# Slice sums of a graph and slice-attention kernel as one-pass products of split operands, one step later, and rows laid out by partition

## What was changed

Slots 0 to 13 sum their slices by one-pass matmuls on F32R operands. GpSimd rounds x1n to rowH and forms the rest rowL (item 9), and rounds two tiles of sw at a time to swH (items 28 and 31); VectorE forms swL (item 31, and item 4 of the next step). TensorE sums rowL swH + rowH swL + rowH swH for two tiles at item 1 and for two at item 6 of the next step; the tail behind the last step makes those of slot 13. Slots 14 and 15 keep the fp32 matmuls. The rows of a slot are laid out four to a partition, for x, adj, x1, sw and out. A small tile (heads) moves to make room.

```diff
+ROWS_SPLIT = 9
+ROUNDS = (28, 31)
+LOWER = (31, 4)
+SPLIT_SLICES = (1, 6)
...
-        adj_v = adj.rearrange("(s a p) (q j) -> s q p a j", a=TA, p=P, j=STEP)
+        adj_v = adj.rearrange("(s p a) (q j) -> s q p a j", a=TA, p=P, j=STEP)
...
+            def split_rows(e):
+                wait_pool(s_x1n, e + 1)
+                wait_pool(s_sl, PAIR * e + 1)
+                pool.tensor_copy(rowH[:, :, :], x1n[:, :, :]).then_inc(s_rw, 1)
+                wait_pool(s_rw, 2 * e + 1)
+                pool.tensor_tensor(rowL[:, :, :], x1n[:, :, :], rowH[:, :, :].bitcast(F32), ALU.subtract).then_inc(s_rw, 1)
+
+            def round_weights(e, a):
+                wait_pool(s_sw, TA * e + PAIR * a + PAIR)
+                wait_pool(s_sl, PAIR * e + a + 1)
+                pool.tensor_copy(swH[:, :, :], sw[:, PAIR * a:PAIR * a + PAIR, :]).then_inc(s_swH, 1)
...
-                    wait_pool(s_st, e)
+                    if general:
+                        wait_pool(s_st, e)
+                    else:
+                        wait_pool(s_swL, PAIR * e)
...
+            def split_slices(e, p):
+                pe.wait_ge(s_rw, 2 * e + 2)
+                pe.wait_ge(s_swL, PAIR * e + p + 1)
+                for i in range(PAIR):
+                    a = PAIR * p + i
+                    mm(pST[:, :], rowL[:, a, :], swH[:, i, :], start=False, stop=False)
+                    mm(pST[:, :], rowH[:, a, :], swL[:, i, :], start=False, stop=False)
+                    last = mm(pST[:, :], rowH[:, a, :], swH[:, i, :], start=False, stop=False)
+                last.then_inc(s_sl, 1)
...
-                        if behind > 1 and n < NG - 1:
+                        if behind > 2 and n in SPLIT_SLICES:
+                            split_slices(s - 3, SPLIT_SLICES.index(n))
+                        if behind > 1:
                             second(s - 2, n, s)
...
-                        if behind > 1 and n == NG - 1:
-                            second(s - 2, n, s)
...
+                split_slices(d - 1, 0)
                 aggregate(e)
                 turn_x1n(d)
                 turns(2)
                 logits(d, 0, e)
+                split_slices(d - 1, 1)
...
+                def lower_weights(self, a):
+                    dve.wait_ge(s_swH, PAIR * self.e + a + 1)
+                    tts(swL[:, :, :], sw[:, PAIR * a:PAIR * a + PAIR, :], swH[:, :, :].bitcast(F32), ALU.subtract)\
+                        .then_inc(s_swL, 1)
...
                         if second:
                             b.at(n)
+                        if second > 1 and n == LOWER[1]:
+                            Second(s - 3).lower_weights(1)
```

More of the change, by code:

```diff
@@ L155, in gnn_ffn @@
         xin = sb("xin", [P, TA, D])
+        over = ExitStack()
+        rowH = sb("rowH", [P, TA, D], F32R, over)
+        over.close()
         hp = sb("hp", [P, TA, D])
@@ L212, in gnn_ffn @@
         gs.close()
+        split = ExitStack()
+        sb("below_split", [P, 16384], F32, split)
+        swH = sb("swH", [P, PAIR, H * G], F32R, split)
+        swL = sb("swL", [P, PAIR, H * G], F32R, split)
+        rowL = sb("rowL", [P, TA, D], F32R, split)
+        split.close()
         top = ExitStack()
-        sb("below_top", [P, 18552], F32, top)
+        sb("below_top", [P, 18944], F32, top)
         fc = sb("fc", [P, DI], F32, top)
-        heads = sb("heads", [P, DI], F32, top)
         cw = sb("cw", [P, 6, 3], F32, top)
@@ L288, in gnn_ffn @@
         fcx = ab(G)
-        yT = z6(KC)
-        yq = z6(KC)
+        heads = ab(DI)
+        yT = heads[:, 0:KC * G].rearrange("p (a b) -> p a b", a=KC)
+        yq = heads[:, KC * G:DI].rearrange("p (a b) -> p a b", a=KC)
         rms = ab(G)
@@ L407, in gnn_ffn @@
         s_st = sem("st_product")
+        s_rw = sem("x1n_rows_split")
+        s_swH = sem("swH_ready")
+        s_swL = sem("swL_ready")
+        s_sl = sem("split_slices_done")
         s_zero = sem("zeroes_made")
@@ L482, in gnn_ffn @@
         block = ctx.enter_context(nc.Block())
-        x_v = x.rearrange("(s a p) d -> s p a d", a=TA, p=P)
+        x_v = x.rearrange("(s p a) d -> s p a d", a=TA, p=P)
         xp_v = x.rearrange("(s c p t) d -> s p c t d", c=TA // 2, p=P, t=2)
-        adj_v = adj.rearrange("(s a p) (q j) -> s q p a j", a=TA, p=P, j=STEP)
-        x1_v = x1_d.rearrange("(s a p) d -> s p a d", a=TA, p=P)
-        sw_v = sw_d.rearrange("(s a p) g -> s p a g", a=TA, p=P)
-        out_v = out.rearrange("(s a p) d -> s p a d", a=TA, p=P)
+        adj_v = adj.rearrange("(s p a) (q j) -> s q p a j", a=TA, p=P, j=STEP)
+        x1_v = x1_d.rearrange("(s p a) d -> s p a d", a=TA, p=P)
+        sw_v = sw_d.rearrange("(s p a) g -> s p a g", a=TA, p=P)
+        out_v = out.rearrange("(s p a) d -> s p a d", a=TA, p=P)
         def wait(eng, s, v):
@@ L701, in keep_factor, with slice_weights @@
                 pool.tensor_copy(dst, c4[:, R_F, :]).then_inc(s_pl, 1)
-            def slice_weights(e, a):
+            def split_rows(e):
[8 more added lines that the diff above has]
+                pool.tensor_copy(swH[:, :, :], sw[:, PAIR * a:PAIR * a + PAIR, :]).then_inc(s_swH, 1)
+            def slice_weights(e, a, general=False):
                 sw = slice_buffer(e)
@@ L719, in first, with second @@
                     sigmoid_roots(e)
-            def second(e, n):
+            def second(e, n, general=False):
                 if n == 3:
@@ L725, in second @@
                     keep_factor(e)
+                if n == ROWS_SPLIT and not general:
+                    split_rows(e)
                 if n in WEIGHTS:
-                    slice_weights(e, WEIGHTS.index(n))
+                    slice_weights(e, WEIGHTS.index(n), general)
+                if n in ROUNDS and not general:
+                    round_weights(e, ROUNDS.index(n))
             def prepare_mixer():
@@ L802, in _ @@
                     for n in range(NG):
-                        second(e, n)
+                        second(e, n, True)
                 prepare_mixer()
@@ L1221, in zero_slices @@
                 pe.wait_ge(s_wc, 1)
-                mm(pST[:, :], zeros[:, :], WcH[:, :].bitcast(F32), start=True, stop=False)
+                mm(pST[:, :], zeros[:, :], WcH[:, :].bitcast(F32), start=True, stop=False).then_inc(s_sl, 1)
             def slices(e, a):
@@ L1233, in slices @@
                 if a == TA - 1:
-                    last.then_inc(s_st, 2 if closes else 1)
+                    last.then_inc(s_st, NSB if closes else 1)
+            def split_slices(e, p):
[7 more added lines that the diff above has]
+                last.then_inc(s_sl, 1)
             def first(e, n):
@@ L1238, in first, with second @@
                     aggregate(e)
-            def second(e, n, sums):
+            def second(e, n, sums, general=False):
                 if n == 9:
@@ L1244, in second @@
                     logits(e, LOGITS.index(n), sums)
-                for a in range(TA):
-                    if n == SLICES[a]:
-                        slices(e, a)
+                if general:
+                    for a in range(TA):
+                        if n == SLICES[a]:
+                            slices(e, a)
             pe.wait_ge(s_flag, 1)
@@ L1279, in _ @@
                 stream(1, 1, False)
-                with pe.Fori(2, NSB - 1) as s:
-                    stream(s, 2, False)
-                stream(NSB - 1, 2, True)
+                stream(2, 2, False)
+                with pe.Fori(3, NSB - 1) as s:
+                    stream(s, 3, False)
+                stream(NSB - 1, 3, True)
                 d, e = NSB - 2, NSB - 1
@@ L1331, in _ @@
                     for n in range(NG):
-                        second(s, n, s + 1)
+                        second(s, n, s + 1, True)
                 for k in range(TAIL_ITEMS):
@@ L1704, in _, with __init__ @@
             class Second:
-                def __init__(self, e):
-                    self.e, self.link = e, Chain(che2, e, CHAIN_B)
+                def __init__(self, e, general=False):
+                    self.e, self.link, self.general = e, Chain(che2, e, CHAIN_B), general
                 def sinh(self):
@@ L1744, in layernorm @@
                     x1n = normed(self.e)
-                    if x1n is not x1n_late:
+                    if self.general:
                         wait(dve, s_st, self.e)
+                    elif x1n is not x1n_late:
+                        wait(dve, s_rw, 2 * self.e)
                     for a in range(TA):
@@ L1789, in at @@
                         self.logits(MAXIMA.index(n))
+                    if n == LOWER[0] and not self.general:
+                        self.lower_weights(0)
                     if n in SUMS:
@@ L1833, in stream @@
                             b.at(n)
+                        if second > 1 and n == LOWER[1]:
+                            Second(s - 3).lower_weights(1)
                         a.at(n)
[L1835 to L1838, removed]
+                stream(1, 0, False)
```

(7 more changed lines are left out.)

## The program it belongs to

```python
# x1: rows after the graph layer and its residual, 8192 x 128
x1n = (x1 - mean(x1)) / sqrt(var(x1) + 1e-5)
xm  = (x1n @ W_x.T + b_x)                              # 8 heads of 64
sw  = softmax((xm @ W_slice.T + b_slice) / temp, -1)   # N x (8*64) slice weights
st  = einsum('bhnc,bhng->bhgc', fx, sw) / (sw.sum(2) + 1e-05)
```

## The kernel as it stood

| what | value |
|---|---|
| median of 3 runs | 963.5 us |
| profiled execution | 963.93 us, its span 962.2 us |
| PE busy | 905.0 us (94%) |
| DVE busy | 703.2 us (72%) |
| ACT busy | 696.0 us (72%) |
| POOL busy | 205.6 us (21%) |
| 200 to 780 us | 393 GB/s, granted TensorE clock 1.00 |
| packets | 128840, 326.04 MB |

### One profiled run, no edit

The page is one execution under the profiler, slowest core; times in us unless marked ns, Lnnn a source line. Parts: engine busy times, 40 slices in busy tenths (PEclk is TensorE's granted clock), DMA queues, the critical chain, the costliest instruction groups (busy, mean ns, idle before and its releaser), DMA issues.

```text
span 962.2 us, 18549 instructions
## 1 busy us (share of the span) xinstructions
PE 905.0 (94%) x5953; PEld 704.8 (73%) x5953; DVE 703.2 (73%) x1441; ACT 696.0 (72%) x1156; POOL 205.6 (21%) x152
## 2 busy tenths in 40 slices
PE   6769999999999999999999999999999997789998
PEld 6647677777777777767677767677777775568998
DVE  5989466878787868696969696968787877536334
ACT  4358698878788888888888888887879796543320
POOL 0063001222131313131313040404031324200000
PEclk9869999999999999999999999999999999879999
DMA  6858999999999999999999999999999974176844
GB/s 198 353 206 339 409 403 408 375 401 386 404 387 405 388 401 386 404 385 409 380 408 383 410 382 410 381 409 384 406 385 404 388 246 154 45 246 204 252 121 110
DMA packets 128840, 326.04 MB, mean 339 GB/s; under 512 B 7816, under 2 KB 46088, under 8 KB 128800
## 3 DMA queue, kind: packets, MB, share of 16 engines
q1 hardware_dynamic: 103984, 301.41, 82.0%
q10 hardware_dynamic: 24816, 24.12, 7.2%
HBM read 301.39 MB, written 24.12 MB: 338 GB/s over the span
## 4 chain that ended last, share of the span: by engine, by line
PE 69%; DVE 19%; issue 6%; ACT 3%; DMA 2%; POOL 1%; ACTq 0%; DVEq 0%; SPq 0%; POOLq 0%
PE acc L1071 38%; PE pair L1071 12%; PE tp L1154 9%; PE pST L1071 5%; DVE mask L1530 4%; DVE r L1765 3%; PE tp L1215 2%; DVE lg L1767 2%; ACT adjT L938 2%; DVE r L1774 2%; PE tp L1444 1%; DVE vst L1489 1%; DMA swl<-slice_weights_scratch 1%; DVE xst L1483 1%; DMA xs<-in_x_dram 1%
## 5 line engine op out<-in xcount | busy, mean ns | idle before, releaser
L938 ACT ACTIVATE adjT<-tp 128x1024 fp32r<-128x1024 uint8 x512 | 493.4, 1034 | 79.9 <-PE acc L1071 51.2
L1071 PE MATMUL acc<-adjT,ghi 128*128 128x512 f32 x1024 | 432.1, 422 | 14.5 <-ACT adjT L938 10.5
L1071 PE MATMUL acc<-adjT,glo 128*128 128x512 f32 x1024 | 402.5, 393 | 0.0
L1530 DVE TENSOR_SCALAR mask<-adj 128x2048 uint8<-128x2048 int32 x256 | 337.1, 1327 | 57.1 <-PE tp L1154 55.2
L1071 PEld LDWEIGHTS acc<-adjT,ghi 128*128 128x128 f32 x1024 | 193.3, 189 | 65.0 <-ACT adjT L938 23.0
L1071 PEld LDWEIGHTS acc<-adjT,glo 128*128 128x128 f32 x1024 | 193.8, 189 | 35.8 <-issue 3.6
L1154 PEld LDWEIGHTS tp<-identb,mask 128*128 128x128 bf16 x2048 | 117.4, 98 | 74.7 <-issue 62.2
L1154 PE MATMUL tp<-identb,mask 128*128 128x128 bf16 x2048 | 159.7, 221 | 2.1 <-DVE flag L1620 2.1
L711 POOL TENSOR_TENSOR sw<-es,r 128x1024 f32<-128x1024 f32 x29 | 76.5, 2640 | 170.4 <-DVE r L1776 170.4
L683 POOL TENSOR_TENSOR c<-c,expo 128x8 f32<-128x8 f32 x16 | 26.3, 1641 | 268.8 <-ACT c L856 268.8
L1765 DVE TENSOR_REDUCE r<-pair 128x16 f32<-128x1024 f32 x29 | 35.4, 1220 | 50.7 <-PE pair L1071 50.7
(11 more groups left out here) (349 smaller groups left out, 988.7 us busy)
## 6 DMA issues: line engine op xcount, KB each, us to landing
adj<-in_adj_dram SPq DMA_DIRECT2D x128, 2048.0 KB, 11.3
slice_weights_scratch<-sw ACTq DMA_DIRECT2D x15, 1024.0 KB, 12.3
swl<-slice_weights_scratch SPq DMA_DIRECT2D x11, 1024.0 KB, 5.9
xs<-in_x_dram SPq DMA_DIRECT2D x16, 256.0 KB, 6.5
xin<-in_x_dram ACTq DMA_DIRECT2D x16, 256.0 KB, 14.7
x_scratch<-x ACTq DMA_DIRECT2D x16, 256.0 KB, 10.1
inT<-slice_weights_scratch SPq DMA_DIRECT2D x4, 1024.0 KB, 8.3
out_dram<-lg SPq DMA_DIRECT2D x16, 256.0 KB, 2.4
```

The source lines that it names most:

```text
L938: act.activation(adjT[:, n % NAT, :], tp8[m % NTP][:, n % GPM, :], ACT.Copy, bias=-FLOOR)\
L1071: return pe.matmul(out_ap, lhsT, rhs, start=start, stop=stop)
L1530: ts(mask[:, h % NMB, :, :], adjb[q % NBUF].rearrange("p (a h j) -> p a h j", a=TA, h=MPQ)[:, :, h % MPQ, :], 0, FLOOR, ALU.is_gt, ALU.add ...
```

## Timing with the edit

The edit cost 7.2% of the run time.

| | before | after |
|---|---|---|
| median | 964.01 us (4 runs) | 1034.26 us (1030.71 to 1034.98, 4 runs) |
| profiled execution, its span | 963.93 us, 962.2 us | 1034.8 us, 1032.1 us |
| PE, DVE, ACT, POOL busy | 905.0, 703.2, 696.0, 205.6 us | 920.5, 758.2, 697.3, 245.6 us |
| granted TensorE clock, mean | 0.975 | 0.949 |
| one step, copy of acc to copy of acc | 46.45 us | 51.67 us in seven of twelve, 51.5 in two, 52.6 to 52.9 in three |

The kernel is 7% slower: the ratio is 1.0719, with a 95% interval of 1.0684 to 1.0753. The forecast was 999 us, with 980 to 1008.

What follows compares the result with a forecast made beforehand. The prediction took TensorE to bound each step up to the first logits and a chain over other engines after them. 13 steps times 2.8 us of new matmuls, 36 us, added to 963.5 gave 999 us, range 980 to 1008.

Steps and rivals of the forecast that it cites:

- the bound stretch: From a slot's first product to its first logits, where the forecast saw no TensorE gap that matters.
- The rival of the forecast: Chain over ScalarE gives way; 3.6 us become 2.8 in each of 13 steps, 953 us; chance of over 0.2% faster 0.12.
- a logarithm (lg): After the first logits: VectorE was said to work through maxima, masks and the logarithm in order, after waiting 3.50 us.
- lengthen the bound stretch in full: Start of the next step: twelve one-pass matmuls per slot, 0.23 us apart, add 2.8 us, 36 us over 13 steps.
- shortens nothing there: After the logits: removing the old slice sums, four about 3.6 us, saves no time since no chain link goes.
- mostly into idle time: Within the steps: added VectorE and GpSimd work falls mostly where those engines are idle.
- some tenths: Per step: GpSimd's first rounding ends about when the second slice weights can start, perhaps adding some tenths of a us.
- the larger packets of the new row layout: They help a transfer that isn't awaited in the steps.
- the microsecond hoped for behind the steps: Behind the steps: larger packets of the row layout may save a microsecond.

## Review

### Why the prediction missed its size

The main cause of the 70 us: the change moved TensorE's slice sums from a stretch of each step in which TensorE waits anyway into one in which it is the limit, and the hole that they left lets the granted clock fall, from 1.00 to between 0.50 and 0.63 in the 4 us behind it. GpSimd's new rounding, which holds up VectorE, adds the rest. A step went from 46.45 to 51.67 us. The 5.2 us are three terms. The last two were each switched off by itself, the first with both of them off:

| term, per step | size | how it shows |
|---|---|---|
| twelve matmuls at 0.23 us in the bound stretch | 2.8 us | with ten of them left out and the other two terms gone, 46.91 us, which is 46.45 plus two matmuls; with six of them moved out of that stretch, 48.70 instead of 50.09 us, the clock held in both |
| lower clock behind the gap | 1.6 us, in three steps of twelve 2.5 to 2.8 | with the gap filled by matmuls of zeros, 50.09 instead of 51.67 us |
| GpSimd's rounding holds up a mask of VectorE | 0.85 us | with the rounding behind the second slice weights, 50.82 instead of 51.67 us |

Over the kernel the terms are 36 us (13 times 2.8), 23 us (1011.1 against 1034.3 us, with the gap filled) and 11 us (13 times 0.85), together the 70 us measured. Twelve steps, from copy of acc to copy of acc, took 65.6 us more than before; the rest fell ahead of them and in the last step. From the first logits of the last step to the end the kernel took 183.1 us before and 182.2 after.

Point by point:

- That each step has a stretch set by TensorE and one set by a chain over VectorE, ScalarE and GpSimd was right. With the old fp32 slice matmuls cut to 32 columns in the kernel before, the kernel took 979.4 us instead of 965.9, and where the clock held a step took the old 46.46 us. So four matmuls worth 3.6 us had been free. The rival of the forecast, that the chain gives way when TensorE is lighter and only work counts (953 us), is refuted by the same run. One reading was off: the operation on VectorE that the forecast calls a logarithm (lg) subtracts the maxima from the logits; nothing hangs on it.
- That the twelve new matmuls lengthen the bound stretch in full, 2.8 us per step and 36 us in all, was right too. Half of them moved by a few items into the gap gave steps of 48.70 us; with all of them in the bound stretch and the gap filled by matmuls of zeros, so that the clock held too, steps took 50.09 us. That is 0.23 us for each of six.
- The step that failed is the sentence that taking the old matmuls away "shortens nothing there", taken as costing nothing. It left a gap of 3.5 us, where before TensorE stood still for under 0.1 us. Behind it the granted clock was 0.50 to 0.63 in the mean of 4 us, that is mostly the 1.2 GHz level instead of 2.4, with matmuls 0.43 us apart instead of 0.23. The first ten matmuls took 3.98 us from start to start of the next, and 2.40 with the gap filled: 1.6 us per step. In three steps the lower level lasted longer, and over the kernel it cost 23 us. The gap was in the forecast's own rows (the store, the evacuations and the copy would stay where they are while TensorE came 3 us earlier); the question what TensorE's clock does behind it wasn't put. The kernel before with these matmuls cut short and nothing added took 1.5% longer, so this step is wrong by itself. The Trainium skill's page "TensorE: Matmul & The Clock Gate", section "HAM oscillation — how this bites in real kernels", describes a kernel that idles between groups of matmuls and starts each group at the lower clock; this trace agrees (granted clock 0.57 behind a wait of 3.48 us), with waits for ScalarE's copy of acc in place of waits for transfers.
- The second miss is that GpSimd's and VectorE's added work would fall "mostly into idle time" and that the rounding might cost some tenths by delaying GpSimd's own next multiplication. The rounding takes 1.1 us and is done in time for that. It holds up VectorE instead: the mask that comes while it runs took 2.07 us instead of 1.2 and ended 1.08 us behind it, two masks took 3.20 us instead of 2.35, and everything up to the copy of acc follows in order. That is 0.85 us per step, 11 us in all. The Trainium skill's page "GPSIMD Engine Reference", section "8. Key points", says that GpSimd shares its SBUF interfaces with VectorE, with contention for VectorE's instructions that have two SBUF inputs or run in a 2-port mode. This trace agrees for the subtraction of two SBUF tiles (2.92 us beside slice weights, 1.23 alone). The masks have one input and are held too; their mode isn't shown by any run. The reduction from PSUM beside the first slice weights took 1.22 us as ever.
- That the larger packets of the new row layout don't matter in the steps was right. The row layout alone, put into the kernel before, gave 963.04 us, 0.9992 of before (0.9968 to 1.0017); the microsecond hoped for behind the steps can't be told from zero.

What stays open: why the clock fell behind some gaps of 2.1 to 2.6 us and not behind others of the same length in the same run, and why the lower level lasted longer in three of the twelve steps.

### What to carry to other kernels

Before moving work to shorten it, ask of both places which engine the step waits for there: cheap work in a bound stretch costs more than dear work in a free one. Work taken out of a free stretch leaves a gap on TensorE, and the first matmuls behind a gap of some microseconds (2.1 to 3.5 here) may run at half the clock. So a hole is better filled, best with the very work that was to be moved: six of the new matmuls in the gap gave 42 us back, some 18 of them for their place, and three matmuls of zeros gave 23. An operation on GpSimd is not free because GpSimd is idle: look at what VectorE runs in the same microsecond, and at what waits for that.

### What the runs showed of the hardware

- Granted clock behind a wait for the copy of acc: with a gap of 0.9 us (zeros added) and of 1.3 us (half of the matmuls moved) it held in all twelve steps; with 2.1 us it fell in nine of twelve, with 2.6 us also in nine of twelve; with 3.5 us it fell in all of them. Where it fell, the mean of the following 4 us was 0.50 to 0.69.
- An operation of VectorE that comes while GpSimd rounds or multiplies behaves as if it waited for GpSimd's end. A mask (128x2048 int32 to uint8, 1.22 us alone) ended 1.08 us behind GpSimd's rounding, another, of 2.93 us, 1.07 us behind the multiplication for the second slice weights in the kernel before, and the subtraction of two SBUF tiles 1.08 us behind the same multiplication after the change. A mask that was under way when the multiplication began took 1.16 us. That it waits rather than runs slowly is read from these ends; no run separates the two.
- GpSimd rounds 128x1024 fp32 to fp32r in 1.04 to 1.11 us, and multiplies as many elements with two inputs in 2.66 us.
- Leaving out work made a kernel slower by 1.5%, and adding matmuls of zeros made one faster by 2.2% (1011.1 against 1034.3 us).
